# Two PSUM banks for quantised attention products, and swapped operands in the final ones

**Profile.** One profiled execution on the slowest core, in us unless ns is written; L12 is line 12 of the kernel. 1 busy time (PEld: TensorE's weight loads), 2 busy tenths in 40 slices (PEclk: granted clock), 3 DMA queues, 4 the chain that ended last, 5 costly groups with the idle time before them and its releaser, 6 DMA issues. The chain is left out here.

```text
span 3070.2 us, 54823 instructions
## 1 busy us (share of the span) xinstructions
PE 2827.8 (92%) x18304; PEld 2279.6 (74%) x18304; DVE 1760.9 (57%) x4468; ACT 1444.4 (47%) x3747; POOL 680.4 (22%) x1147
## 2 busy tenths in 40 slices
PE   5799989998999887599999997999999999999997
PEld 4566666666656654499999996888888888888886
DVE  6788889898888886433333335343344433343432
ACT  4577767777777775211111112444444444444442
POOL 1222222222222221233333322121111111111110
PEclk9899999999999997799999998999999999999997
DMA  4443333333333332410010004000000000000100
GB/s 142 83 81 77 79 81 84 77 79 86 81 79 79 79 80 45 129 64 27 27 36 32 27 21 137 22 34 28 27 27 27 27 27 27 27 27 27 34 15 14
DMA packets 325753, 169.11 MB, mean 55 GB/s; under 512 B 274240, under 2 KB 290624, under 8 KB 325696
## 3 DMA queue, kind: packets, MB, share of 16 engines
q1 hardware_dynamic: 325696, 168.39, 22.1%
HBM read 76.07 MB, written 25.17 MB: 33 GB/s over the span
## 5 line engine op out<-in xcount | busy, mean ns | idle before, releaser
L594 ACT ACTIVATE e<-S,bias,qk_scale 128x256 f32<-128x256 f32 x1024 | 563.1, 564 | 65.6 <-DVE e L706 61.6
L689 DVE TENSOR_REDUCE negmax<-S 128x4 f32<-128x1024 f32 x256 | 312.4, 1220 | 132.6 <-PE S L503 131.0
L706 DVE TENSOR_SCALAR e<-e,rsum 128x256 f16<-128x256 f32 x1024 | 291.7, 348 | 2.5
L564 ACT ACTIVATE shifted<-PJ,round_col,inv 128x512 f32<-128x512 f32 x192 | 149.2, 777 | 274.6 <-PE PJ L157 274.6
L1553 POOL TENSOR_TENSOR mid_partsB<-mid_actB,mid_partsB 128x256 fp32r<-128x256 f32 x128 | 101.1, 790 | 638.6 <-DVE mid_partsB L1458 638.6
L148 PE MATMUL PJ<-w_a_wo,oT 128*128 128x512 f32 x512 | 239.8, 613 | 0.9 <-ACT oT L603 0.9
L157 PE MATMUL PJ<-hT,w_a_wq 128*128 128x256 f32 x1536 | 207.9, 294 | 22.6 <-DVE hT L684 18.8
L157 PEld LDWEIGHTS PJ<-hT,w_a_wq 128*128 128x128 f32 x1536 | 195.1, 198 | 36.6 <-issue 36.6
L594 ACT ACTIVATION_READ_ACCUMULATOR e<-S,bias,qk_scale 128x1 f32 x1024 | 209.1, 204 | 0.0
L157 PE MATMUL AG0B<-h_partsB,upB 128*128 128x256 f32 x1536 | 200.2, 287 | 7.8 <-POOL h_partsB L1548 6.6
L157 PE MATMUL AG0A<-h_partsA,upA 128*128 128x256 f32 x1536 | 199.5, 287 | 7.1 <-POOL h_partsA L1548 3.4
(11 more groups left out here) (182 smaller groups left out, 5575.8 us busy)
## 6 DMA issues: line engine op xcount, KB each, us to landing
x_in<-in_x_dram SPq DMA_DIRECT2D x16, 512.0 KB, 3.7
ctx_in<-in_ctx_dram SPq DMA_DIRECT2D x16, 512.0 KB, 3.7
mid_dram<-x SPq DMA_DIRECT2D x16, 512.0 KB, 2.7
y_inA<-mid_dram SPq DMA_DIRECT2D x16, 512.0 KB, 3.7
part_dram<-x3A SPq DMA_DIRECT2D x16, 512.0 KB, 4.1
y_inB<-mid_dram SPq DMA_DIRECT2D x16, 512.0 KB, 3.5
kv_in<-in_ctx_dram SPq DMA_DIRECT2D x16, 512.0 KB, 4.3
baseB<-part_dram SPq DMA_DIRECT2D x16, 512.0 KB, 3.3
```

The lines of the kernel that those rows point to most:

```text
L564: nc.scalar.activation(shifted[:, bank, :], PJ[bank][:], ACT.Identity, bias=round_col[:, 0:1], scale=inv[:, d:d + 1]).then_inc(pj_emptied[ ...
L594: nc.scalar.activation(e[:, s, i, :], S[s][:, i // 2, i % 2, :], ACT.Exp, bias=bias[:, s, i:i + 1], scale=qk_scale[:, ph.a:ph.a + 1], accu ...
L689: nc.vector.tensor_reduce(negmax[:, g % 2, :], S[g % 2][:].rearrange("p i q n -> p (i q) n"), AX_X, ALU.max, negate=True).then_inc(max_don ...
L706: nc.vector.tensor_scalar(e16[:, s, i, :], e[:, s, i, :], rsum[:, s, i:i + 1], ROUND16, ALU.mult, ALU.add).then_inc(prob_scaled, 1)
```

**Timings so far.**

| what | value |
|---|---|
| time, median of 3 runs | 3071.86 us (3070.25 to 3072.57) |
| the profiled execution's own time | 3071.94 us |
| span in its profile | 3070.2 us |
| mean granted clock of TensorE | 0.972 |
| PE busy | 2827.8 us (92%) |
| PE weight load (PEld) busy | 2279.6 us (74%) |
| DVE busy | 1760.9 us (57%) |
| ACT busy | 1444.4 us (47%) |
| POOL busy | 680.4 us (22%) |

**Reference program.**

```python
def fq(x, delta, zp):                       # 8 bits
    return (clip(round(x / delta) + zp, 0, 255) - zp) * delta

def attn(x, ctx, wq, wk, wv, wo, bo, dq, dk, dv, dw):      # 16 heads of 32 channels
    q, k, v = heads(x @ wq), heads(ctx @ wk), heads(ctx @ wv)
    p = softmax(fq(q, dq, 128) @ fq(k, dk, 128).T * 32 ** -0.5)
    return merge(fq(p, dw, 0) @ fq(v, dv, 128)) @ wo + bo

h1 = ln(x, ln1_g, ln1_b);  x = attn(h1, h1, a1...) + x
h2 = ln(x, ln2_g, ln2_b);  x = attn(h2, ctx, a2...) + x
a, g = split(ln(x, ln3_g, ln3_b) @ ff_w1 + ff_b1)          # 512 -> 2 x 2048
x = a * gelu(g) @ ff_w2 + ff_b2 + x                        # 2048 -> 512

q = ln(x, p_ln1) @ Wq.T + bq                               # 8 heads of 64 channels
k, v = ln(ctx, p_ln2) @ Wk.T + bk, ln(ctx, p_ln2) @ Wv.T + bv
out = x + merge(softmax(q @ k.T / 8) @ v)
```

**Modification.** In the quantised stage `O` becomes two banks, one for each half of a phase's heads, and the first product of a half waits for the copy out of its own bank only. In the last attention the final product of a pair of heads has the values as the loaded operand and the transposed probabilities as the moving one, so its result stands with channels on partitions, the two heads of a pair on partitions 0 to 63 and 64 to 127. Two copies (`act_oT4`, `dve_oT4`) bring it to SBUF, and `pe_back4` transposes it back behind the key projections. The products of a pair now stand right behind the scores of the next pair, ahead of the down product. Semaphores and waits follow from this; `oT4` shares its memory with the exponentials.

```diff
@@ -367,7 +367,7 @@
             delta_w4 = sb(one, "delta_w4", [P, 2, 4])
 
             S = [ps(one, f"S{i}", [P, 2, 2, TOK]) for i in range(2)]
-            O = ps(one, "O", [P, 2, TOK])
+            O = [ps(one, f"O{i}", [P, 2, TOK]) for i in range(2)]
             PJ = [ps(one, f"PJ{i}", [P, 512]) for i in range(2)]
 
             ln = ln_sems("ln")
@@ -514,14 +514,15 @@
                 pe.wait_ge(probs_turned[g % 2], turned_count(ph, g))
                 if g == 0:
                     pe.wait_ge(quantised, ph.v_at)
-                if g % (GROUPS // 2) == 0 and not (isinstance(ph.n, int) and ph.n == 0 and g == 0):
-
-                    pe.wait_ge(oT_done, 2 * ph.n + g // (GROUPS // 2))
+                half = g // (GROUPS // 2)
+                if g % (GROUPS // 2) == 0 and not (isinstance(ph.n, int) and ph.n == 0):
+
+                    pe.wait_ge(oT_done, 2 * ph.n + half - 1)
                 for i in range(2):
                     h = 2 * g + i
                     r = DH0 * (h % 4)
                     for kc in range(TT):
-                        ins = nc.tensor.matmul(O[r:r + DH0, (h // 4) % 2, :],
+                        ins = nc.tensor.matmul(O[half][r:r + DH0, (h // 4) % 2, :],
                                                vQ[ph.tiles][:, kc, h * DH0:(h + 1) * DH0],
                                                pT[:, g % 2, 4 * i + kc:4 * i + kc + 3:2, :], start=(kc == 0),
                                                stop=(kc == TT - 1))
@@ -600,7 +601,7 @@
                 if half == 0 and ph.o_fill:
 
                     wait_filled(act, ph.o_fill)
-                nc.scalar.activation(oT[:, 2 * half:2 * half + 2, :], O[:], ACT.Copy,
+                nc.scalar.activation(oT[:, 2 * half:2 * half + 2, :], O[half][:], ACT.Copy,
                                      scale=wv_scale[:, ph.a:ph.a + 1]).then_inc(oT_done, 1)
 
             def late(ph, prev, g):
...
@@ -1250,16 +1254,27 @@
                                                       e4[:, h % 2, qt, kc * P:(kc + 1) * P], ident[:])
                     ins.then_inc(probs4_transposed, 1)
 
-                def pe_pv4(pe, b, h):
-                    n = H1 * b + h
-                    pe.wait_ge(p4T_done, n + 1)
+                def pe_pv4(pe, b, p):
+                    pe.wait_ge(p4T_done, H1 * b + 2 * p + 2)
+                    if p == 0:
+
+                        pe.wait_ge(normed, TT * b)
+                    for kc in range(TT):
+                        for i in range(2):
+                            h = 2 * p + i
+                            ins = nc.tensor.matmul(O4[p // 2][i * DH1:(i + 1) * DH1, (p % 2) * TOK:(p % 2 + 1) * TOK],
+                                                   v4[:, kc, h * DH1:(h + 1) * DH1], p4T[:, i, kc, :],
+                                                   start=(kc == 0), stop=(kc == TT - 1))
+                    ins.then_inc(pv4_done, 1)
+
+                def pe_back4(pe, b):
+
+                    pe.wait_ge(oT4_done, 2 * (b + 1))
                     for qt in range(TT):
-                        for kc in range(TT):
-                            ins = nc.tensor.matmul(O4[qt][:, h * DH1:(h + 1) * DH1],
-                                                   p4T[:, h % 2, kc, qt * P:(qt + 1) * P],
-                                                   v4[:, kc, h * DH1:(h + 1) * DH1], start=(kc == 0),
-                                                   stop=(kc == TT - 1))
-                    ins.then_inc(pv4_done, 1)
+                        for p in range(H1 // 2):
+                            ins = nc.tensor.transpose(O4[qt][:, p * P:(p + 1) * P],
+                                                      oT4[:, p, qt * P:(qt + 1) * P], ident[:])
+                        ins.then_inc(back4_done, 1)
 
                 def q_ready(b):
                     return fill2(b, "q") + 1
@@ -1278,15 +1293,13 @@
                         if attend and f % 2 == 1:
                             for h in (f - 1, f):
                                 pe_transpose4(pe, b - 1, h)
+                        if attend and f >= 2 and f % 2 == 0:
+                            pe_pv4(pe, b - 1, f // 2 - 1)
                         if f >= 2:
                             pe_down(pe, b, f - 2)
-                        if attend and f >= 2 and f % 2 == 0:
-                            for h in (f - 2, f - 1):
-                                pe_pv4(pe, b - 1, h)
                     pe_down(pe, b, HC - 2)
                     if attend:
-                        for h in (H1 - 2, H1 - 1):
-                            pe_pv4(pe, b - 1, h)
+                        pe_pv4(pe, b - 1, H1 // 2 - 1)
                     if attends:
                         for j in range(2):
                             pe_turn(pe, b, "cT", j)
@@ -1294,6 +1307,8 @@
                     if attends:
                         for j in range(2):
                             pe_project(pe, b, "k", j, last)
+                        if attend:
+                            pe_back4(pe, b - 1)
                         if not last:
                             for j in range(2):
                                 pe_turn(pe, b, "h3T'", j)
@@ -1359,8 +1374,15 @@
                     nc.scalar.activation(gate[:, f % 2, :], AG[f % 2][:, TOK:2 * TOK], ACT.Gelu,
                                          bias=ff_b1[:, c:c + 1]).then_inc(gate_done, 1)
 
+                def act_oT4(act, b):
+                    act.wait_ge(pv4_done, H1 // 2 * (b + 1))
+                    nc.scalar.copy(oT4[:, 0:2, :], O4[0][:].rearrange("p (h n) -> p h n", h=2)).then_inc(oT4_done, 1)
+
                 def act_exp4(act, b, h):
                     act.wait_ge(max4_done, H1 * b + h + 1)
+                    if h == 0:
+
+                        act.wait_ge(back4_done, TT * b)
                     for qt in range(TT):
                         nc.scalar.activation(e4[:, h % 2, qt, :], X4[h % 2][:, qt, :], ACT.Exp,
                                              bias=negmax4[:, h % 2, qt:qt + 1],
@@ -1369,7 +1391,7 @@
                 def act_p4T(act, b, h):
                     act.wait_ge(probs4_transposed, H1 * b + h + 1)
                     if h >= 2:
-                        act.wait_ge(pv4_done, H1 * b + h - 1)
+                        act.wait_ge(pv4_done, H1 // 2 * b + h // 2)
                     nc.scalar.copy(p4T[:, h % 2], X4[h % 2]).then_inc(p4T_done, 1)
 
                 def act_sequence2(act, b, attend=attends, last=False):
@@ -1385,6 +1407,8 @@
                                 act_p4T(act, b - 1, h)
                         if f == TURN_AT and not attends and not last:
                             act_post(act, b, "h3T'")
+                    if attend:
+                        act_oT4(act, b - 1)
                     if attends:
                         act_post(act, b, "cT", last)
                         act_post(act, b, "k", last)
@@ -1464,12 +1488,17 @@
                     nc.vector.tensor_reduce(negmax4[:, h % 2, :], X4[h % 2], AX_X, ALU.max, negate=True).then_inc(
                         max4_done, 1)
 
+                def dve_oT4(dve, b):
+                    dve.wait_ge(pv4_done, H1 // 2 * (b + 1))
+                    nc.vector.tensor_copy(oT4[:, 2:4, :], O4[1][:].rearrange("p (h n) -> p h n", h=2)).then_inc(
+                        oT4_done, 1)
+
                 def dve_result(dve, b):
 
                     dve.wait_ge(exp4_done, TT * H1 * (b + 1))
                     nc.vector.reciprocal(rsum4[:], sums4[:]).then_inc(rsum4_done, 1)
                     dve.wait_ge(rsum4_done, b + 1)
-                    dve.wait_ge(pv4_done, H1 * (b + 1))
+                    dve.wait_ge(back4_done, TT * (b + 1))
                     dve.wait_ge(stored, 16 * b + 1)
                     dve.wait_ge(x3_bv_done, b + 1)
                     for qt in range(TT):
@@ -1514,6 +1543,8 @@
                             ln_xhat(dve, ln4, y_in, xhatB, ln_no(b, "h3T'"))
                         if f == TURN_AT and not attends and not last:
                             dve_post(dve, b, "h3T'")
+                    if attend:
+                        dve_oT4(dve, b - 1)
                     if attends:
                         dve_post(dve, b, "cT", last)
                         dve_x3(dve, b)
@@ -1678,6 +1709,7 @@
                         if attends:
                             for h in range(H1):
                                 dve_max4(dve, B - 1, h)
+                            dve_oT4(dve, B - 1)
                             dve_result(dve, B - 1)
 
                     @block.scalar
@@ -1695,6 +1727,7 @@
                                     act_exp4(act, B - 1, h)
                                 for h in (2 * p, 2 * p + 1):
                                     act_p4T(act, B - 1, h)
+                            act_oT4(act, B - 1)
 
                     @block.tensor
                     def _(pe):
@@ -1712,10 +1745,9 @@
                                 for h in (2 * p, 2 * p + 1):
```

(10 more changed lines are left out.)

**After the run.** Change in run time: -1.6%.

The kernel after takes 3020.93 us, median of four runs (3019.35 to 3024.08), against 3071.19 us before in the same comparison. The ratio is 0.9837 with a 95% interval of 0.982 to 0.9854: some 50 us faster. I had forecast 2988 us, a gain of 84 us; the time lies inside my range, but the gain is 60% of what I had counted. The measured gain is 1.6% of the time before. I had given 0.95 to a faster kernel; where only a difference of 2% is called faster, the kernel counts as the same, and to that I had given 0.02. Those chances were too sure: my own range reached up to 3032 us, a gain of 1.3%.

The account below looks back on a forecast made before the run. The prediction took TensorE to bound both stages. From 3072 us it took 35 for the quantised stage and 51 for the attending half, and added 2 for the end: 2988 us, range 2950 to 3032.

Parts of the forecast that it names:

- TensorE bounds both stages: Both stages: TensorE is the bound, busy 1084.4 of 1090 us in the attending half and 953.9 of 1100 us in the quantised stage.
- The quantised stage gains about 35 of 50 us of waits: Quantised stage: two banks remove 50.4 us of waits for ScalarE's copy; about 35 gained, with VectorE and ScalarE close behind.
- share that I had set off for the other engines: Quantised stage: only about 35 of the 50 us of waits counted as gained, as VectorE and ScalarE stand close behind TensorE.
- A pair of final products falls from 1.98 to 0.95 us: Attending half: swapped products of two heads overlap on column halves, so four pairs take 3.8 us a sequence, not 7.9.
- The place ahead of the down products takes nothing off: Attending half: moving the products ahead of the down products gains nothing by itself, as their inputs are ready.
- Eight transposes back cost 0.93 us, and the copies are hidden: Attending half, each sequence: eight new transposes cost 0.93 us; two copies hide behind the down product and key projections.
- Nothing else is counted for a sequence: Attending half: only the swap and transposes back count, net 7.9 - 3.8 - 0.9 = 3.2 us a sequence, 51 us over 16.
- The end costs 2 us more: After the last sequence: the copy and the transposes add some 2 us that nothing hides.

**Why the prediction was right in direction and range, and too high on the gain.**

The measured outcome, 50 us less (3071.19 to 3020.93 us), has two causes of about the same size. Two banks for the quantised products alone gave 3045.27 us, 25 us of it: a round (two attentions of a sequence) had three waits of 1.2 us for ScalarE to copy the last half out, and two of them were worth their length, less what a lower clock took. The other 25 us come from the last attention, where the products of two heads run side by side on the two column halves of the array: a kernel that differs from the full change only in the order of these products took 3022.21 us, and the same with both heads on one half 3074.23 us.

- **TensorE bounds both stages.** Right for half B: there it was busy 995 of 1000 us after the change, and what was taken from its stream showed in the time. In the quantised stage it holds only in part: of 36.0 us of removed waits in ten rounds 10.9 us came back as a wait for VectorE.
- **The quantised stage gains about 35 of 50 us of waits.** Right in kind, too high: 28 us by the traces, 25 us in the run with this part alone. Of three waits a round one was worth nothing, since right behind it TensorE meets a wait for the normalised x1 that VectorE makes, and that wait grew from 0.89 to 1.98 us. With this one wait put back the kernel took 3014.51 us, not slower. With 14 waits of this place in the 50 us, 14 x 1.09 = 15 us came back, the very share that I had set off for the other engines; but I had not worked it out from what stands behind each wait, so that it fits is luck. What I put at nothing is the clock: TensorE's granted clock fell from 1.00 to 0.50 in six of twelve rounds after the change and in one of twelve before, 1.3 us or so each time, some 6 us in all.
- **A pair of final products falls from 1.98 to 0.95 us.** This is the term that was most off. The mechanism, side by side on column halves, is right. But 1.98 us was the span of the weight loads, whose beginning lies beside the matmul ahead; from start to start the old pair cost 1.70 us. The new pair costs 1.02 us, of which 0.39 us are a pause behind it, and the step from the matmul ahead to its start grew from 0.70 to 0.79 us where it stands behind a down product. With the products in their old place, behind the down products, the stretch from the scores of one pair to the next took 11.86 us against 12.45 before: the swap saved 0.59 us a pair, not 1.03. (The runs show 1.02 us for eight instructions on two halves and 1.87 us for the same eight on one.)
- **The place ahead of the down products takes nothing off.** Wrong. With the products behind the down products the kernel took 3032.09 us, 11 us more. Scores (64*128 in the trace) and products (128*64) both use a part of the array. TensorE's weight loads pause between scores and products (0.33 us), between either and whole-array work behind them (0.33 to 0.39 us), and between a down product and products behind it (0.36 us); ahead of the scores they pause 0.13 us. With products right behind scores one of three pauses goes, worth 0.21 us a pair. I had looked only at whether the inputs were ready, not at what stands next to what.
- **Eight transposes back cost 0.93 us, and the copies are hidden.** Right: 0.87 us. With ScalarE's wait moved as told in the next point, TensorE was busy all 900.00 us from 2000 to 2900 us, so the copies are hidden.
- **Nothing else is counted for a sequence.** Wrong, and the largest omission. ScalarE got a second wait, for the transposes back, between the first gate activation (Gelu) and the first exponential of a sequence. The load of the exponential's table then no longer ran beside VectorE's search for the maximum but behind it, 1.4 us later, and 0.8 us of that reached TensorE. With that wait moved ahead of the gate a sequence took 70.97 us in place of 71.78 and the kernel 3011.66 us. (The load takes 1.28 us in the trace. In the kernel before it starts 0.02 us behind the gate's end, and the first exponential 1.30 us behind the load's start.)
- **The end costs 2 us more.** The cost itself is there: from the last product to the scaling of the result it is 2.8 us after and 0.1 us before, with a copy of 0.69 us and the transposes of 1.88 us in between. But the end as a whole is shorter. In the last 30 us of the kernel before, TensorE's mean granted clock was 0.50 (1.00 from 2000 to 3000 us), and there a pair of old products took 3.5 us; of the new pairs at the end three took 2.0 us and one 1.08. From the third last store of `out` to the end the kernel after is 4.5 us shorter, only 1.3 of which is the ordinary gain of a sequence. The prediction priced the last pairs as if at a granted clock of 1.00.

In sum for a sequence of half B: swap 4 x 0.59 = 2.36 us, place 0.62 us, transposes back -0.87 us, table load -0.81 us, together 1.30 us against 1.28 measured. I had 4.1 - 0.9 = 3.2 us.

**What to carry to other kernels.**

Price an operation that is to be replaced by the distance from its start to the next operation's start in the same stream, not by the span of its weight loads, and read the pauses between weight loads that the trace shows around it (here 0.33 us behind the scores, 0.36 us between a down product and the part-array products, 0.38 to 0.39 us behind those, and only 0.13 us ahead of the scores). Here part-array products right behind part-array scores saved 0.21 us a pair. Here an extra wait in front of an activation that needs a new table also held the table load, which started 1.85 us behind the gate's start and not 0.49 us; with the wait ahead of the previous activation a sequence took 70.97 us in place of 71.78. Here a removed wait with another right behind it was worth nothing (3014.51 us with it put back, 3020.93 us without): read what TensorE needs next before summing.

**What the runs showed of the hardware.**

The order in which two heads on different column halves are issued made no difference (3022.21 us one head after the other, 3020.93 us by turns): the eight instructions take 1.02 us either way, and start in four twos, the two some 10 ns apart and one two 0.21 to 0.27 us behind the other. On one half they start one by one, 0.21 us apart after the first. I had expected 0.45 us more for each pair. Which head's instructions make up a two the trace does not tell; that both halves must be in use is shown by the 1.87 us on one half.

The granted clock fell to 0.50 in six of twelve rounds of the quantised stage after the change and in one of twelve before, though TensorE was busier (658.4 of 699.5 us against 653.5 of 719.3). Each fall cost about 1.3 us. All six falls after the change lie in one projection, the first behind a wait of 1.98 us for VectorE; the other kernels with this long wait have six to eight falls, and with one wait put back, which brought it to 0.89 us, two are left, behind a wait of 0.89 us each. So the falls go with the longer wait, but no run isolates the cause, and why every second round is spared stays open.
